# Three of the nine moves of a group's probabilities begun by ScalarE, six by SyncE

## The diff under test

ScalarE begins the first three moves of the table directly behind its copy, after waiting for that copy to be done and for `weigh` of two groups ago; SyncE begins the other six. ScalarE's moves count on semaphores of their own, which `weigh` and the next copy into the same buffer wait for as well. The order of the steps on every engine is kept.

```diff
-LANDED = 16 * SLABS
+LANDED = 16 * 6
+LANDED_ACT = 16 * 3
...
-        def moves_done(i, g, back):
+        def moves_done(i, g, back, landed=LANDED):
 
-            return LANDED * (2 * i + (g - back) // 2 + 1)
+            return landed * (2 * i + (g - back) // 2 + 1)
+
+        TABLE = [(WIN, WIN, 0, 0, 0), (2 * WIN, WIN, 0, NW, P - WIN), (3 * WIN, WIN, 0, NW + 1, 0)]
+        TABLE += [(t * 2 * WIN, 2 * WIN, w, t * (NW + 1) + w, (w - 1) * WIN) for t in range(TT) for w in range(1, NW)]
...
                 sp.wait_ge(S["pc_set"], done(i, g))
                 wait(sp, "o_mm", done(i, g, 2))
-                moves = [(WIN, WIN, 0, 0, 0), (2 * WIN, WIN, 0, NW, P - WIN), (3 * WIN, WIN, 0, NW + 1, 0)]
-                moves += [(t * 2 * WIN, 2 * WIN, w, t * (NW + 1) + w, (w - 1) * WIN) for t in range(TT) for w in range(1, NW)]
-                for r, n, w, slab, d0 in moves:
+                for r, n, w, slab, d0 in TABLE[3:]:
                     sp.dma_start(pT[d0:d0 + n, k, slab, :], pc[r:r + n, k, w, :]).then_inc(S[f"moved{k}"], 16)
...
                 act.wait_ge(S["pt_mm"], done(i, g))
                 wait(act, f"moved{k}", moves_done(i, g, 2))
+                wait(act, f"moved{2 + k}", moves_done(i, g, 2, LANDED_ACT))
                 act.activation(pc[:, k].rearrange("p w (h n) -> p h w n", h=HG),
                                PS[:, 6, :].rearrange("p (h w n) -> p h w n", h=HG, w=NW), ACT.Copy).then_inc(S["pc_set"], 1)
+                wait(act, "o_mm", done(i, g, 2))
+                act.wait_ge(S["pc_set"], done(i, g))
+                for r, n, w, slab, d0 in TABLE[:3]:
+                    act.dma_start(pT[d0:d0 + n, k, slab, :], pc[r:r + n, k, w, :]).then_inc(S[f"moved{2 + k}"], 16)
...
                 pe.wait_ge(S[f"moved{k}"], moves_done(i, g, 0))
+                pe.wait_ge(S[f"moved{2 + k}"], moves_done(i, g, 0, LANDED_ACT))
```

More of the change, by code:

```diff
@@ L193, in bass_dual_attention @@
         split_hi split_lo xh_set xl_set s_qk s_v sq_set v_set ss_set over_set ssm_set ssl_set guess_set nw1_set nw2_set nw3_set rn_set t1_set t2_set add_set qn_set
-        tq_mm tk_mm qT_set kz_set s_mm mx_set sub_set exp_set sum_set inv_set pn_set pt_mm pc_set moved0 moved1 o_mm o_set
+        tq_mm tk_mm qT_set kz_set s_mm mx_set sub_set exp_set sum_set inv_set pn_set pt_mm pc_set moved0 moved1 moved2 moved3 o_mm o_set
         f_y f_x1 f_cen f_sq f_var f_ln f_rs f_rq f_xa f_u f_xm f_xn f_gm f_gev f_gelu f_am f_h f_y2 f_new
```

## The program it belongs to

```python
def local_attention(q, k, v):          # 16 heads of 64, WINDOW = 32
    bq = q.reshape(b, h, nw, w, d)
    bk2, bv2 = look(bk), look(bv)      # each window and the one before it: 64 keys
    sim = jnp.einsum('bhwie,bhwje->bhwij', bq, bk2) * QK_SCALE
    sim = jnp.where(mask, -jnp.finfo(sim.dtype).max, sim)
    attn = jax.nn.softmax(sim, -1)
    return jnp.einsum('bhwij,bhwje->bhwie', attn, bv2)

for i in range(6):
    x = attn_layer(shift_tokens(x), Wqkv[i], q_scale[i], k_scale[i], Wo[i]) + x
    x = ffn_layer(shift_tokens(x), ln_g[i], ln_b[i], W1[i], b1[i], W2[i], b2[i]) + x
```

## Where the time went without the edit

| | before |
|---|---|
| median of 3 runs | 2102.27 us (2099.93 to 2104.52) |
| profiled execution | 2100.67 us, span 2098.9 us |
| TensorE (PE) busy | 1912.1 us, 91% of the span |
| ScalarE (ACT) busy | 1583.1 us, 75% |
| VectorE (DVE) busy | 1575.7 us, 75% |
| GpSimd (POOL) busy | 1460.0 us, 70% |
| chain that ended last | PE 40%, SyncE's issues (SPq L338) 24%, DMA 9% |
| the nine moves | 1728 in all, 0.596 us median to begin one, 1.8 us from issue to landing |

### One profiled run, no edit

The page is one execution under the profiler, slowest core; times in us unless marked ns, Lnnn a source line. Parts: engine busy times, 40 slices in busy tenths (PEclk is TensorE's granted clock), DMA queues, the critical chain, the costliest instruction groups (busy, mean ns, idle before and its releaser), DMA issues.

```text
span 2098.9 us, 55481 instructions
## 1 busy us (share of the span) xinstructions
PE 1912.1 (91%) x18114; PEld 1501.2 (72%) x18114; DVE 1575.7 (75%) x2298; ACT 1583.1 (75%) x3135; POOL 1460.0 (70%) x2210
## 2 busy tenths in 40 slices
PE   3999996899999999999999999999999999999985
PEld 2777774677777777777777777777777777777763
DVE  4777774677787878787878787878787878787773
ACT  2666664687888888888888888888888888888873
POOL 2323224877787878787878787878787878787770
PEclk9999998999999999999999999999999999999999
DMA  4000000111111111111111111111111111111111
GB/s 95 5 8 4 8 5 5 27 35 33 38 31 46 42 36 32 36 32 45 43 34 33 34 40 47 31 36 31 46 41 37 30 37 30 47 40 37 31 33 35
DMA packets 153863, 69.99 MB, mean 33 GB/s; under 512 B 39604, under 2 KB 152770, under 8 KB 153794
## 3 DMA queue, kind: packets, MB, share of 16 engines
q1 hardware_dynamic: 153794, 69.17, 13.3%
HBM read 19.77 MB, written 1.05 MB: 10 GB/s over the span
## 4 chain that ended last, share of the span: by engine, by line
PE 40%; SPq 24%; DMA 9%; issue 5%; ACT 3%; DVE 0%; ACTq 0%; POOL 0%; DVEq 0%; POOLq 0%
SPq L338 24%; PE PS L1226 10%; DMA pT<-pc 9%; PE PS L1156 6%; PE PS L1184 6%; PE PS L1241 5%; PE PS L1200 4%; PE PS L1296 3%; PE PS L1169 3%; ACT pc L673 3%; PE PS L1255 1%; PE PS L1193 1%; PE PS L1210 1%; PE PS L1261 0%; ACT arena L648 0%
## 5 line engine op out<-in xcount | busy, mean ns | idle before, releaser
L497 POOL TENSOR_TENSOR arena<-arena,rn 128x512 f32<-128x512 f32 x384 | 392.9, 1045 | 29.1 <-POOL rn L485 9.3
L468 POOL TENSOR_TENSOR arena<-arena 128x512 f32<-128x512 f32 x192 | 245.5, 1278 | 103.5 <-DVE arena L896 103.5
L1226 PE MATMUL PS<-pT,arena 128*64 128x160 f32 (+1 forms) x3072 | 232.7, 294 | 87.0 <-DMA pT<-pc 87.0
L889 DVE TENSOR_TENSOR arena<-PS,rot 128x1024 f32<-128x1024 f32 x192 | 234.0, 1219 | 71.5 <-ACT arena L622 60.6
L1226 PEld LDWEIGHTS PS<-pT,arena 128*64 128x64 f32 x3072 | 187.1, 137 | 136.3 <-issue 69.0
L458 POOL TENSOR_TENSOR arena<-arena,rinv 128x512 f32<-128x512 f32 x192 | 200.8, 1046 | 101.3 <-DVE rinv L924 101.2
L1184 PE MATMUL PS<-ident,arena 128*128 128x128 f32 x1536 | 238.1, 278 | 28.6 <-ACT arena L648 16.8
L469 POOL TENSOR_TENSOR arena<-arena 128x512 f32<-128x512 f32 x192 | 247.2, 1287 | 0.0
L896 DVE TENSOR_TENSOR arena<-PS,rot 128x1024 f32<-128x1024 f32 x192 | 233.4, 1216 | 1.4
L1184 PEld LDWEIGHTS PS<-ident,arena 128*128 128x128 f32 x1536 | 175.4, 141 | 80.5 <-issue 45.5
L903 DVE TENSOR_REDUCE ss<-arena 128x16 f32<-128x1024 f32 x192 | 231.9, 1208 | 0.0
(11 more groups left out here) (147 smaller groups left out, 4719.2 us busy)
## 6 DMA issues: line engine op xcount, KB each, us to landing
pT<-pc SPq DMA_DIRECT2D x1152, 32.0 KB, 1.9
w_raw<-in_L_ffn_Wqkv SPq DMA_DIRECT2D x56, 192.0 KB, 2.6
pT<-pc SPq DMA_DIRECT2D x576, 16.0 KB, 1.8
wo<-in_L_ffn_Wo SPq DMA_DIRECT2D x6, 512.0 KB, 4.1
w<-in_L_ffn_W SPq DMA_DIRECT2D x6, 341.0 KB, 3.3
sk<-xT SPq DMA_DIRECT2D x2, 512.0 KB, 6.3
result<-x_tok SPq DMA_DIRECT2D x4, 256.0 KB, 2.8
x_tok<-in_L_attn_x SPq DMA_DIRECT2D x1, 896.0 KB, 5.5
```

The costliest lines, as they stand in the source:

```text
L468: pool.tensor_tensor(s4[:, :, 0:hd], s4[:, :, 0:hd], r4[:, :, hd:DH], ALU.add)
L497: pool.tensor_tensor(dst, src, norm.to_broadcast([P, TT, HG, DH]), ALU.mult).then_inc(S["qn_set"], 1)
L889: dve.tensor_tensor(t1[:, g % 2].rearrange("p (u h d) -> p u h d", u=4, h=HG), qk4, cos, ALU.mult).then_inc(S["t1_set"], 1)
L1226: last = pe.matmul(PS[e * DH:(e + 1) * DH, 2, a * N + q0:a * N + q0 + n], v[:, p, g, t, h * DH:(h + 1) * DH], pT[:, k, slabs, h * WIN:(h + ...
```

## On the chip

The kernel now needs 12.5% more time.

The changed kernel takes 2365.66 us (median of 4 runs, 2364.14 to 2373.59), against 2103.39 us for the kernel before on the same chip: slower by 262.3 us, a ratio of 1.1251 with a 95% interval of 1.1214 to 1.1288. The forecast had the side right (slower) and the size wrong: 2215 us, and the measured time lies above its upper bound of 2300 us.

The account below looks back on a forecast made before the run. It took TensorE as today's bound (33.5 of 35.3 us busy) and ScalarE as the next: 29.0 + 7.7 + 0.4 = 37.1 us, +85 us, or some 38 us, +125 us. It took +115 us: 2215 us, range 2110 to 2300.

Parts of the forecast that it names:

- TensorE's waits for the moves: TensorE waits 77.8 us for moves of the probabilities; SyncE's last move starting 1.9 us earlier removes most, at best 78 us.
- What a move costs ScalarE: Beginning moves behind ScalarE's copy: 0.64 us each as on SyncE, 7.7 us an iteration, plus 0.1 us a group.
- ScalarE's idle time would be used up: ScalarE's 29.0 us busy plus 7.7 and 0.4 gives a 37.1 us period with no idle time left.
- imperfect overlap: ScalarE's delay not fully taken up by its waits: period some 38 us instead of 37.1, +125 us on the run.
- ScalarE's two longest waits for TensorE: ScalarE's waits of 96.0 and 89.3 us, about 4 us an iteration, take up part of the delay from its moves.
- the forecast's own floor: With all the delay taken up, the period grows 1.8 us to 37.1 on about 47 iterations, +85 us.
- The strongest way to the other side: A ScalarE move costs 0.1 us, 1.2 us an iteration vanishing in idle time: about 2045 us; chance of faster 0.20.
- the forecast's own sum of 8.1 us held: ScalarE's added time an iteration: 7.7 us for beginning moves plus 0.4 us for waiting on its own copies.

## Review

### Why the prediction had the side right and the size wrong

**The main cause.** Beginning a DMA takes ScalarE's own time, and behind its copy nothing overlaps it. The three moves of a group hold ScalarE for 2.2 to 2.6 us, 9.4 us an iteration. The measured 262.3 us over 47 iterations lengthen the period of 35.3 us by 5.6 us, so about 3.8 us of the 9.4 are taken up. The granted clock of TensorE, 0.96 in 8 of 45 iterations, accounts for some 6 us of the profiled execution. Two runs show from both sides that the time held is the cause. With all nine moves left on SyncE and three idle ones added on ScalarE the kernel took 2403.9 us instead of 2100.9; with two copies of a dead tile on ScalarE, which held it 8.1 us an iteration, and no added DMA at all it took 2300.5 us instead of 2102.1 (one execution each). In both, as in the change, all but 3.3 to 3.9 us of the time held went into the period.

**That TensorE's waits for the moves are on the path, at best 78 us: right, slightly small.** With six moves on SyncE and none on ScalarE (three slabs left out) the kernel took 2010.9 us, 90 us less. But this gain exists only while TensorE bounds the iteration. In iterations at granted clock 1.00 the change took 41.05 us, and the kernel with all nine moves on SyncE and three idle ones on ScalarE 41.3 us, with ScalarE held 0.3 us longer: beside a ScalarE that bounds the iteration nothing of the gain shows.

**What a move costs ScalarE: right in kind.** The forecast took SyncE's 0.64 us, since no row priced one on ScalarE. Three took 1.97 us, 0.66 us each. The Trainium skill, page "DMA: Bandwidth & Descriptors", section "SWDGE vs HWDGE vs iDMA", says that a DMA started from ScalarE is made by the same hardware path as one from SyncE; the trace agrees, with a median of 0.62 us against 0.60. The forecast missed what stands around them: it had 0.1 us a group for all that is not a move, and 0.3 to 0.6 us were lost, most of it before the next step starts. That makes 9.4 us an iteration instead of 8.1, about 60 us of the run.

**That ScalarE's idle time would be used up: the step that failed.** The forecast added 7.7 + 0.4 us to 29.0 us busy and called 37.1 us the new period, as if all of today's 6.3 us of idle time could take up delay, then allowed some 38 us for imperfect overlap. The period became 41.1 us. It had the better figure in hand: it read ScalarE's two longest waits for TensorE as about 4 us an iteration that take up part of the delay, near the 3.8 us that were. 8.1 less 4 would have added 4.1 us an iteration, 193 us, and 9.4 less 4 would have added 254 us; but its sum then used up all of the idle time instead. ScalarE still idles 2.8 us an iteration for TensorE while it is itself what the others wait for. One such wait shows why it stays. Before the change ScalarE's timeline read:

```profile
1213.56 0.60 ACT L682 ACTIVATE arena<-PS 128x512 f32<-128x512 f32 x1
1214.04 0.64 ACT L664 ACTIVATE arena<-arena 128x512 f32<-128x512 f32 x1
1215.81 0.60 ACT L648 ACTIVATE arena<-PS 128x512 f32<-128x512 f32 x1 [1.13 <-PE PS L1184]
```

After it, the wait of the same step (the queries of group 1) is 1.15 us, and TensorE's timeline just ahead of it reads:

```profile
1432.30 1.99 PE L1249 MATMUL PS<-arena,wo 128*128 128x256 f32 x8
1434.13 0.60 PE L1191 MATMUL PS<-ident,arena 128*128 128x128 f32 x4
```
In both kernels TensorE goes from the weighing that ScalarE's copy of the outputs waits for, through the output projection (1.99 us) to the transposes (0.60 us), while ScalarE has only two steps of 0.6 us in its fixed order. A delay of ScalarE elsewhere then shifts both sides alike, which is a reading of the two traces and was not tried by itself. ScalarE's waits for TensorE shrank from 5.1 to 2.8 us an iteration and not to nothing. The remaining 2.8 us are about 130 us of the run and the largest part of the miss. With 60 us for the longer standstill and the 85 us of the forecast's own floor they give 275 us, near the 270 us by which the profiled execution (2373.6 us) exceeded the kernel before; the median exceeded it by 262. That this one chain holds all of the 2.8 us wasn't tried.

**The strongest way to the other side, a cheap move at 2045 us: did not come.** It stood on a price of 0.1 us a move; the trace has 0.66 us. No run held ScalarE for as little as the 1.2 us an iteration that were to vanish. With one move a group begun by ScalarE and eight by SyncE, held 3.6 us an iteration, the kernel took 2099.2 us against 2100.9 before, but 2010.9 us with the six of SyncE alone: a standstill of that size cost what the gain brought. The 2045 us had no sum of its own; the gain without any price ended lower still.

**The range, 2110 to 2300 us: too low.** Its upper end was 4.2 us on the period; the forecast's own sum of 8.1 us held, brought about by two copies of a dead tile and no move on ScalarE, already lengthened the period by 4.2 us and ended at 2300.5 us.

### What to carry to other kernels

A DMA begun by a compute engine is charged to that engine as if it were an instruction of 0.6 us or more, and the busy share does not show it: add it by hand. Don't count an engine's idle time as free room: of 6.2 us here only about 3.5 were filled, and the likely reason is that an engine in lockstep with another keeps part of its waits however late it is. Don't add a gain and a price that bound different engines: the 90 us that the shorter list of SyncE brings were gone as soon as ScalarE bounded the iteration. Where a compute engine must begin DMAs, put them behind instructions that still run and long after what they wait for: the same twelve moves of an iteration cost 164 us less there, though that kernel (2201.7 us) was still 101 us slower than the one before.

### What the runs showed of the hardware that was not expected

- ScalarE can begin DMAs while its own earlier instructions run: with the moves behind squares and exponentials they overlapped, and the four standstills of an iteration were 4.9 us instead of 9.0. One added wait for those instructions ahead of each three moves brought the time from 2201.7 to 2332.4 us.
- A step whose operand address is computed from the loop counter starts later behind the moves: `xh<-sk` came 0.44 us after the last move had been begun, the others 0.05 to 0.19 us. Ahead of the change it followed its predecessor without a gap. That the address is the reason was not tried.
- TensorE's granted clock fell for short times in some of the kernels. Before the change it was 1.00 (2.4 GHz) in all of 45 iterations. In the kernel with three idle moves it was 0.96 on the mean in 22 of 45, and such an iteration took about 1 us more (42.4 against 41.3 us). In one of them it was 0.50 (1.2 GHz) from 1014.5 to 1016.0 us, shortly after a stretch of 1.5 us in which TensorE was busy for 0.11 us. The kernel with the two dead copies, whose TensorE was busy for 1277 of 1500 us against 1262 us in the one with the idle moves, had 1.00 throughout; what decides between them was not tried.
- The Trainium skill, page "DMA: Bandwidth & Descriptors", section "Issuing engines are not separate DMA queues", says that starting DMAs on several engines saves only the time that it takes to start them, "which is usually small relative to the DMA itself". The first half agrees with the trace: the moves landed no faster, in 1.9 us from ScalarE and 1.8 us from SyncE. The second does not hold for these moves of 16 KB: 0.66 us to begin one is a third of the 1.9 us to its landing.
